# A cross-attention and ternary feed-forward kernel: the lead-in, one weight fetch and the tail put in another order

## The diff under test

It has these parts; the loop body of the later pairs stays as it is.

- **Warm-up:** 15 transposes, then the wait for the first context and `turn_ctx(0)`, then 6 more.
- **Wv:** it is loaded in two halves, the first ahead of the weights of pair 1, each with its own semaphore; `turn_wv(0)` and `turn_wv(1)` stand before `turn_k(0)`. `ctx_copy(0)` moves behind `square_k(0)` on ACT.
- **DVE in the lead-in:** the splitting of Wq(1) moves behind `k_norm(0)`, and `q_norm(0)` ahead of `k_lo(0)`.
- **POOL:** for pairs 0 and 1 queries and keys are normalized by calls of their own; for pair 1 `query_norms(1)` comes before `key_norms(1)`. A wait on ACT (ssek_done) goes with it.
- **Products:** product 2 goes to bT[1] and stands behind `turn_q(1)`; `turn_k(1)` waits for 3 emptied products. Products 3 and 4 stand at the end of step -1, and 5 to 7 in step 0 at the places of 4 to 6. ACT and DVE empty product 2 in step -1, ahead of `q_hi(1)` and `q_lo(1)`, and the rest in step 0. `attend(0, 0)` waits for 6.
- **W_fc:** its fetch stands behind the loads of pair 5, ahead of those of pairs 6 and 7; the wait for the 8 products moves with it.
- **Tail:** `up(0)` moves behind `attend(30, 0)`; `ln_rstd(8, 3)` moves on POOL behind the third addition into ha; the direct sums of tiles 14 and 15 move ahead of `down(14)`.

```diff
-        WARM = 26
+        WARM = [15, 6]
         wv_banks = [bO, bY, bS[0], bS[1]]
-        ww_banks = [bO, bY, bO, bY, bO, bY, bY, bY]
-
-        WW_FREE = [0, 0, 1, 2, 3, 4, 6, 7]
+        ww_banks = [bO, bY, bT[1], bO, bY, bO, bY, bY]
+
+        WW_FREE = [0, 0, 0, 1, 2, 4, 5, 7]
         wt_banks = [bB, bA, bB, bA]
...
+            load_wv(0)
             load_k(1)
             load_q(1)
-            sp.dma_start(Wvr[:, :, :], Wv.rearrange("p (h d) -> p h d", d=D)).then_inc(s_wv, 16)
+            load_wv(1)
...
                 load_k(n)
                 load_q(n)
-            sp.wait_ge(ww_done, PAIRS)
-            sp.dma_start(fpr[0].rearrange(flat3).rearrange("p (j d) -> p j d", j=HT),
-                         W_fc.rearrange("(j p) d -> p j d", p=P)).then_inc(s_ffn[0], 16)
+                if n == 5:
+                    sp.wait_ge(ww_done, PAIRS)
+                    sp.dma_start(fpr[0].rearrange(flat3).rearrange("p (j d) -> p j d", j=HT),
+                                 W_fc.rearrange("(j p) d -> p j d", p=P)).then_inc(s_ffn[0], 16)
...
+            def key_norms(n):
+                gp.wait_ge(sqk_done, n + 1)
+                gp.tensor_scalar(sse[:, UT:2 * UT], ss[:, UT:2 * UT], EPS * D, None, ALU.add).then_inc(ssek_done, 1)
+                gp.wait_ge(ssek_done, n + 1)
+                if n >= 1:
+                    gp.wait_ge(kn_done, n)
+                gp.tensor_tensor(rr[:, UT:2 * UT], sse[:, UT:2 * UT], mhalf[:, 0:UT], ALU.pow).then_inc(rk_done, 1)
+
+            def query_norms(n):
+                gp.wait_ge(sqq_done, n + 1)
+                gp.tensor_scalar(sse[:, 0:UT], ss[:, 0:UT], EPS * D, None, ALU.add).then_inc(sse_done, 1)
+                gp.wait_ge(sse_done, n + 1)
+                if n >= 1:
+                    gp.wait_ge(qn_done, n)
+                gp.tensor_tensor(rr[:, 0:UT], sse[:, 0:UT], mhalf[:, 0:UT], ALU.pow).then_inc(r_done, 1)
...
+            key_norms(0)
+            query_norms(0)
             split_k_hi(1)
             split_k_lo(1)
             ctx_low(0)
             split_q_hi(2)
             split_q_lo(2)
+            query_norms(1)
+            key_norms(1)
             for i in range(-1, STEPS):
-                if pair(i + 2):
+                if pair(i + 2) and i >= 0:
                     norms(i + 2)
                 if i + 3 < PAIRS:
...
-            ln_rstd(2 * B, B - 1)
...
+                if m == 2:
+                    ln_rstd(2 * B, B - 1)
...
+                if n == 2:
+                    act.wait_ge(ssek_done, n)
...
             square_k(0)
+            ctx_copy(0)
             ctx_hi(1, bS[1][:, :])
             ctx_hi(2, bS[0][:, KT * P:2 * KT * P])
             square_q(0)
+            wv_copy(0)
             act.wait_ge(s_gg, 1)
             k_hi(0)
-            for n in range(H // 4):
-                wv_copy(n)
+            wv_copy(1)
+            wv_copy(2)
+            wv_copy(3)
             q_hi(0)
...
             def turn_k(n):
                 pe.wait_ge(kn_done, n + 1)
+                if n == 1:
+                    pe.wait_ge(wwl_done, 3)
...
-                    pe.wait_ge(wwl_done, 5)
+                    pe.wait_ge(wwl_done, 6)
...
-            for _ in range(WARM):
+            for n in range(sum(WARM)):
+                if n == WARM[0]:
+                    pe.wait_ge(s_c[0], 16)
+                    turn_ctx(0, bS[0][:, 0:KT * P])
                 pe.transpose(bA[:, 0:P], ident[:, :], ident[:, :])
-            pe.wait_ge(s_c[0], 16)
-            turn_ctx(0, bS[0][:, 0:KT * P])
...
             queries(0)
+            pe.wait_ge(s_wv[0], 16)
+            turn_wv(0)
+            turn_wv(1)
             turn_k(0)
-            pe.wait_ge(s_wv, 16)
-            for n in range(H // 4):
-                turn_wv(n)
+            pe.wait_ge(s_wv[1], 16)
+            turn_wv(2)
+            turn_wv(3)
...
                     turn_w(3)
-                    up(0)
                 if pair(i):
                     attend(i, 0)
+                if i == STEPS - 2:
+                    up(0)
                 if i == STEPS - 1:
                     up(1)
                 if pair(i + 2):
                     turn_q(i + 2)
+                if i == -1:
+                    wv_wo(2)
...
-                if m == 2 * HT - 1:
-                    sums_f(1, h4[(2 * HT - 2) % 3], False, False)
-                    pe.wait_ge(h4_done, 2 * HT)
-                    sums_f(1, h4[(2 * HT - 1) % 3], False, True)
                 down(m)
...
                     sums_f(1, ha[:, 1, :], True, False)
+                    pe.wait_ge(h4_done, 2 * HT - 1)
+                    sums_f(1, h4[(2 * HT - 2) % 3], False, False)
+                    pe.wait_ge(h4_done, 2 * HT)
+                    sums_f(1, h4[(2 * HT - 1) % 3], False, True)
...
+            ctx_lo(1, bS[1][:, :])
+            ctx_lo(2, bS[0][:, KT * P:2 * KT * P])
+            k_norm(0)
             dve.wait_ge(s_wq[1], 16)
             dve.tensor_copy(Wqh[1], Wqr[1][:, :, :]).then_inc(wqh1_done, 1)
             dve.wait_ge(wqh1_done, 1)
             dve.tensor_tensor(Wql[1], Wqr[1][:, :, :], Wqh[1].bitcast(f32), ALU.subtract).then_inc(wql1_done, 1)
-            ctx_lo(1, bS[1][:, :])
-            ctx_lo(2, bS[0][:, KT * P:2 * KT * P])
-            k_norm(0)
+            q_norm(0)
             k_lo(0)
-            q_norm(0)
             q_lo(0)
```

More of the change, by code:

```diff
@@ L161, in xattn_ffn @@
         s_wk = [sem("s_wk0"), sem("s_wk1")]
-        s_wv = sem("s_wv")
+        s_wv = [sem("s_wv0"), sem("s_wv1")]
         s_wo = [sem("s_wo0"), sem("s_wo1")]
@@ L234, in xattn_ffn @@
         wql1_done = sem("wql1_done")
-        ssek0_done = sem("ssek0_done")
-        rk0_done = sem("rk0_done")
+        ssek_done = sem("ssek_done")
+        rk_done = sem("rk_done")
         f1_done = sem("f1_done")
@@ L314, in load_q, with load_wv @@
                              Wq.rearrange("(c p) n -> p c n", p=P)[:, :, p:p + 2 * D]).then_inc(s_wq[n % 2], 16)
+            def load_wv(m):
+                hs_ = slice(m * H // 2, (m + 1) * H // 2)
+                sp.dma_start(Wvr[:, hs_, :], Wv.rearrange("p (h d) -> p h d", d=D)[:, hs_, :]).then_inc(s_wv[m], 16)
             def load_wo(m):
@@ L597, in _ @@
             act.activation(Wqh[0], Wqr[0][:, :, :], ACT.Copy).then_inc(wqh0_done, 1)
-            ctx_copy(0)
             x_hi(1)
@@ L620, in _ @@
                 if i == 0:
-                    ww_hi(2)
                     ww_hi(3)
-                if i == 1:
-                    ww_hi(7)
+                    ww_hi(4)
                 if pair(i):
@@ L627, in _ @@
                 if i == 0:
-                    ww_hi(4)
+                    ww_hi(5)
                 if i == STEPS - 2:
@@ L635, in _ @@
                 if i == 0:
-                    ww_hi(5)
+                    ww_hi(6)
                 if pair(i):
@@ L643, in _ @@
                     ww_hi(1)
+                    ww_hi(2)
                 if pair(i + 2):
@@ L650, in _ @@
                 if i == 0:
-                    ww_hi(6)
+                    ww_hi(7)
                 if pair(i + 3):
@@ L812, in wv_wo @@
                     pe.wait_ge(wvt_done, 2)
-                if n >= 2:
+                if WW_FREE[n]:
                     pe.wait_ge(wwl_done, WW_FREE[n])
@@ L900, in _ @@
                 if i == 0:
-                    wv_wo(4)
+                    wv_wo(5)
                 if pair(i):
@@ L911, in _ @@
                 if i == 0:
-                    wv_wo(5)
+                    wv_wo(6)
                 if i == STEPS - 2:
                     turn_w(3)
-                    up(0)
                 if pair(i):
                     attend(i, 0)
+                if i == STEPS - 2:
+                    up(0)
                 if i == STEPS - 1:
@@ L934, in _ @@
                 if i == 0:
-                    wv_wo(6)
+                    wv_wo(7)
                 if pair(i + 2):
@@ L938, in _ @@
                 if i == -1:
-                    wv_wo(2)
                     wv_wo(3)
-                if i == 0:
-                    wv_wo(7)
+                    wv_wo(4)
                 if i == STEPS - 3:
@@ L1044, in k_norm @@
             def k_norm(n):
-                if n == 0:
-                    dve.wait_ge(rk0_done, 1)
-                else:
+                if n < 2:
+                    dve.wait_ge(rk_done, n + 1)
+                if n >= 1:
                     dve.wait_ge(kt_done, n)
@@ L1169, in _ @@
                 if i == 0:
-                    ww_lo(2)
                     ww_lo(3)
-                if i == 1:
-                    ww_lo(7)
+                    ww_lo(4)
                 if pair(i + 1):
@@ L1178, in _ @@
                 if i == 0:
-                    ww_lo(4)
+                    ww_lo(5)
                 if pair(i + 2):
@@ L1186, in _ @@
                 if i == 0:
-                    ww_lo(5)
+                    ww_lo(6)
                 if pair(i + 1):
@@ L1197, in _ @@
                     ww_lo(1)
+                    ww_lo(2)
```

(2 more changed lines are left out.)

## What the kernel has to compute

```python
# layer 1: cross-attention
xn = layernorm(x)
q = rmsnorm(xn @ Wq, gq);  k = rmsnorm(ctx @ Wk, gk);  v = ctx @ Wv     # per head
attn = softmax(q @ k.T / sqrt(128))
x = x + concat_heads(attn @ v) @ Wo
# layer 2: feed-forward with ternary weights (scale per group of 64)
h = relu(layernorm(x) @ tern(W_fc).T) ** 2
x = x + rms_norm(h) @ tern(W_proj).T
```

## The kernel as it stood

| | |
|---|---|
| time, median of 3 runs | 344.18 us (343.06 to 346.47) |
| the profiled execution | 344.1 us, span 342.0 us, 2.1 us around it |
| busy: PE, PEld | 322.7 us (94%), 313.6 us (92%) |
| busy: DVE, ACT, POOL | 268.2 us (78%), 267.5 us (78%), 209.3 us (61%) |
| mean granted clock | 0.993 |

### Its profile

The page is one execution under the profiler, slowest core; times in us unless marked ns, Lnnn a source line. Parts: engine busy times, 40 slices in busy tenths (PEclk is TensorE's granted clock), DMA queues, the critical chain, the costliest instruction groups (busy, mean ns, idle before and its releaser), DMA issues.

```text
span 342.0 us, 8028 instructions
## 1 busy us (share of the span) xinstructions
PE 322.7 (94%) x2610; PEld 313.6 (92%) x2610; DVE 268.2 (78%) x567; ACT 267.5 (78%) x1053; POOL 209.3 (61%) x303
## 2 busy tenths in 40 slices
PE   7789799799999999999999999999999999897994
PEld 6778699699999999999999999999999998795984
DVE  2557488677798987888898788888987877677973
ACT  3778687588888888888888888888888888576760
POOL 3775759655886666766656856666668552209651
PEclk9999999899999999999999999999999999999999
DMA  6961014400000000000000000000000000000003
GB/s 207 367 204 52 3 47 125 169 2 0 3 0 3 3 0 2 1 3 3 1 2 2 1 2 0 4 2 0 3 3 0 3 1 2 0 2 0 3 19 104
DMA packets 10392, 11.51 MB, mean 34 GB/s; under 512 B 752, under 2 KB 9968, under 8 KB 10224
## 3 DMA queue, kind: packets, MB, share of 16 engines
q1 hardware_dynamic: 10064, 11.01, 9.8%
q10 hardware_dynamic: 288, 0.00, 0.0%
HBM read 9.96 MB, written 1.05 MB: 32 GB/s over the span
## 4 chain that ended last, share of the span: by engine, by line
PE 77%; DVE 6%; issue 5%; POOL 5%; ACT 4%; DMA 2%; SPq 0%; POOLq 0%; DVEq 0%; ACTq 0%
PE bT L764 7%; PE bO L674 4%; PE bO L676 4%; PE bO L675 4%; PE bY L674 4%; PE bA L674 4%; PE bA L676 4%; PE bA L675 4%; PE bY L676 4%; PE bS L674 4%; PE bY L675 4%; PE bT L732 4%; PE bS L675 4%; PE bS L676 4%; PE bT L741 4%
## 5 line engine op out<-in xcount | busy, mean ns | idle before, releaser
L405 POOL TENSOR_SCALAR Pr<-Pr,rs 128x256 f32<-128x256 f32 x128 | 65.4, 523 | 58.9 <-DVE rs L1071 53.1
L538 ACT ACTIVATE Pr<-bS,nb 128x256 f32<-128x256 f32 x128 | 59.2, 472 | 0.0
L400 POOL TENSOR_TENSOR rr<-sse,mhalf 128x8 f32<-128x8 f32 x31 | 51.7, 1666 | 2.6
L1064 DVE TENSOR_REDUCE nb<-bS 128x2 f32<-128x512 f32 x64 | 44.1, 689 | 7.4 <-PE bS L676 3.8
L546 ACT ACTIVATE PTh<-bT 128x512 fp32r<-128x512 f32 x64 | 39.2, 615 | 13.1 <-PE bT L764 13.1
L1025 DVE TENSOR_TENSOR PTl<-bT,PTh 128x512 fp32r<-128x512 f32 x64 | 43.5, 680 | 3.4 <-ACT PTh L546 3.3
L552 ACT ACTIVATE Oh<-bO 128x256 fp32r<-128x256 f32 x64 | 25.4, 397 | 23.1 <-PE bO L676 22.9
L674 PE MATMUL bO<-PTh,ch 128*128 128x256 f32 x128 | 39.3, 307 | 3.5 <-DVE PTl L1025 2.4
L674 PE MATMUL bY<-WWh,Oh 128*128 128x256 f32 x128 | 41.3, 323 | 1.3 <-DVE WWl L1025 1.3
L1025 DVE TENSOR_TENSOR Ol<-bO,Oh 128x256 fp32r<-128x256 f32 x64 | 26.8, 419 | 18.1 <-ACT Oh L552 18.0
L764 PE MATMUL bT<-ident,Pr 128*128 128x128 f32 x256 | 38.4, 272 | 0.0
(11 more groups left out here) (202 smaller groups left out, 1137.1 us busy)
## 6 DMA issues: line engine op xcount, KB each, us to landing
Wqr<-in_L_xattn_Wq SPq DMA_DIRECT2D x8, 256.0 KB, 4.3
Wor<-in_L_xattn_Wo SPq DMA_DIRECT2D x2, 1024.0 KB, 9.8
Wkr<-in_L_xattn_Wk SPq DMA_DIRECT2D x8, 128.0 KB, 2.9
Wvr<-in_L_xattn_Wv SPq DMA_DIRECT2D x1, 1024.0 KB, 7.8
WvT<-in_L_ffn_W_fc SPq DMA_DIRECT2D x1, 1024.0 KB, 6.4
Wor<-in_L_ffn_W_proj SPq DMA_DIRECT2D x1, 1024.0 KB, 8.1
out<-xn SPq DMA_DIRECT2D x4, 256.0 KB, 2.1
xt<-in_x SPq DMA_DIRECT2D x1, 768.0 KB, 10.9
```

The lines of the kernel that those rows point to most:

```text
L400: gp.tensor_tensor(rr[:, :], sse[:, :], mhalf[:, 0:2 * UT], ALU.pow).then_inc(r_done, 1)
L405: last = gp.tensor_scalar(Pr[u][:, t, :], Pr[u][:, t, :], rs[u][:, t:t + 1], 1.0, ALU.mult, ALU.mult)
L538: last = act.activation(Pr[u][:, t, :], bS[u][:, t * SKV:(t + 1) * SKV], ACT.Exp, bias=nb[u][:, t:t + 1], scale=1.0, accum_out=su[u][:, t: ...
L1064: dve.tensor_reduce(nb[u][:, :], bS[u][:, :].rearrange("p (t k) -> p t k", t=QT), AX.X, ALU.max, negate=True).then_inc(nb_done[u], 1)
```

## Forecast, written ahead of the run

Bound by PE in later pairs (8.2 us each), by a chain of waits, no full engine, in the lead-in. 344.1 - 4.2 - 3.6 - 1.0 - 1.55 - 1.2 = 332.5 us; range 330.2 to 336.2.

## Measured

Run time went down by 2.9%.

The changed kernel takes 334.31 us (median of 6 runs, 333.35 to 335.73); the kernel before takes 344.35 beside it (6 runs). The ratio is 0.9705, 95% interval 0.966 to 0.975: faster, and 334.31 lies in the range, 1.8 us above the forecast. The profiled execution takes 333.35 us, with a span of 331.6 us: 10.4 us less span than before, and 0.35 us less around it.

The account below looks back on a forecast made before the run.

Parts of the forecast that it names:

- W_fc: Near 60 us: earlier fetch removes ACT's stall, PE's wait and the half-clock stretch; 4.2 us, bounds 3.9 to 4.4.
- rival 3: Near 60 us: another late arrival replaces W_fc and half of the 4.2 stays; 334.6 us, chance 0.06.
- The lead-in: Start to first scores of pair 2: these start at 38.7 instead of 42.30; 3.6 us, bounds 2.0 to 4.4.
- rival 1: Lead-in: third product's low part is 1.6 us late, delaying pair 1's keys; gain only 2.0, 334.1 us, chance 0.14.
- rival 4: Warm-up: its split leaves PE at 1.2 GHz up to 38 us; slower, 352 us, chance 0.03.
- Wq(2) later than 16.3: Lead-in: Wq(2) landing later than 16.3 us would show the forecast wrong; its transfer was waited for until 16.29.
- up(0): Tail, head of pair 30: up(0) fills PE's wait for a head's low part; 1.0 us, bounds 0.5 to 1.1.
- ln_rstd: Tail: POOL's additions run before the inverse deviation, so ACT and PE wait less; 1.55 us, bounds 0.6 to 2.0.
- late next: the normalization: Tail, ln_rstd: normalization, transposition and rounding of x's second half come late next; PE reaches them 1.6 us earlier.
- rival 2: Tail: POOL's additions hold up DVE's normalization, one more block costing 0.85 us; 333.4 us, chance 0.08.
- The last sums: Tail end: 8 sum products ahead of down(14) bring the scaling earlier; 1.2 us, bounds 0.6 to 1.4.
- the output half to be scaled is complete at 336.5: Tail end, last sums: this half's completion sets the scaling's start, at 336.5 instead of 337.73.

Follow-up runs that it names:

- W_fc back: Changed kernel with the fetch of W_fc behind the loads of all pairs again; 336.7 us, ratio 0.9775.
- norms joined: Changed kernel with one addition and one power over 8 columns for pair 1, behind its keys' squares, as before; 335.99 us, ratio 0.9744.
- sums apart: Changed kernel with the four sums over POOL's accumulated tiles ahead of block 13 of the down projection; 334.9 us, ratio 0.9719.
- changed kernel again: The changed kernel itself, unaltered, timed again on the same chip beside a kernel with three mends; 334.2 us, ratio 0.9696.
- fourth addition held back: Changed kernel with POOL's fourth addition waiting for the normalization of x's last tiles; 334.39 us, ratio 0.9688.
- sums back: Changed kernel with the last two sums of squares between the last two blocks of the down projection, as before; 334.95 us, ratio 0.9713.
- third order: Four sums ahead of block 13, 8 in a row later: changed kernel with this alone 334.9 us, with two further mends 334.2 us.
- W_fc alone: Kernel before with only the early fetch of W_fc; 340.05 us, ratio 0.9858.

## Review

### Why the prediction was right, and where it was off

The forecast held, because the two large terms were right.

**W_fc:** 4.2 forecast. From the first scores of pair 2 to the low part of one pair's keys far behind it is 278.21 - 42.30 = 235.91 us before and 270.48 - 38.69 = 231.79 after, 4.1 less. Alone the edit was worth 4.1 to 5.7; its undoing in the changed kernel cost 2.4 by the medians, which stays open. No other late arrival took its place (rival 3): the step takes 8.2 us. The line of the kernel before:

```profile
278.21 0.75 DVE L1058 SCALAR_TENSOR_TENSOR kl<-bT,gg,kh 128x512 fp32r<-128x512 f32 x1 [1.52 <-ACT kh L531]
```

**The lead-in:** 3.6 forecast, 3.61 in the profiles, and at equal landing of Wq(2) 3.8 (26.01 against 22.20). Of that the products' order makes 1.65 and the separate norms 0.6, each undone alone; the remaining 1.5 was not divided. The margin of 0.3 us at the third product held: rival 1 did not come about. Nor did rival 4: the granted clock is 1.00 in every window of the first 10 us, before and after.

Pair 0's queries came 0.6 us later than the walk said, and 0.4 of it is the length of their power, 1.45 us instead of 1.04, beside DVE's subtraction for Wq(1). In four other traces (W_fc back, norms joined, sums apart, changed kernel again) they stood at 14.14 to 14.28, as forecast. In the first trace it did not matter, as the landing of Wq(2), named as late next, took over.

One sign by which the forecast was to be wrong did show, Wq(2) later than 16.3: POOL began on it at 16.49 in the first trace. That an earlier landing would have brought anything there is not shown: with the start at 16.15 (fourth addition held back) PE's own work came last, and the first scores of pair 2 stood at 38.68, as against 38.69. A later landing does cost: POOL began between 16.15 and 17.50 us in the traces with the changed lead-in, and pair 2's first scores stood 22.17 to 22.21 us behind it in every one whose norms and products were the change's own, but for that earliest (22.53).

One reading of the prediction was off, without consequence: the second among PE's waits of the first 76 us is the 1.9 us at the start for POOL's identity, not the 1.7 for normalized queries.

**up(0):** 1.0 forecast. Undone it cost 0.91, and from the keys' low part to the head of pair 30 it is 293.78 - 278.21 = 15.57 us before and 285.12 - 270.48 = 14.64 after, 0.93 less.

Two terms of the tail failed. **ln_rstd** was put at 1.55 and measured 1.07. The step that failed is "late next: the normalization", which took the normalization at its old length: POOL's additions, now running ahead, ran into it and made it 2.53 us long. This is rival 2, given a chance of 0.08. Its mechanism is shown by the run with the addition held back, 0.73 us alone against 2.53 with two additions; on the path it cost 0.51 us, not the 0.85 of the rival. Without it the term would be 1.07 + 0.51 = 1.58, as forecast. By the Trainium skill (SBUF — State Buffer, "Who interferes with whom") DVE in its two-port modes and POOL lock each other out of a shared port pair for a whole instruction; the traces agree: 0.73, 1.71 before and 2.53 after can be read as no, one and two such blocks of 0.8 to 1.0 us.

**The last sums** were put at 1.2 with a lower bound of 0.6. The mean square did come 1.4 us earlier than the rest of the tail (11.04, against 9.68 at the first scaling). The step that failed is "the output half to be scaled is complete at 336.5": it took full clock for granted. At full clock the end of 5.58 us would make the term 1.03. The first trace kept 0.8 of it, the second trace of the same program lost 1.1, and over nine traces the edit is worth nothing (6.60 against 6.61). In runs whose clock stays full it may be worth its 1.0; the times do not separate it.

1.2 here and 0.5 at ln_rstd are 1.7 us, and the median stands 1.8 above the forecast. That the two agree so well is in part luck: the 0.35 us won outside the span were not in the forecast, and such small differences the runs cannot tell.

What lowers the clock in the last products is not settled. For the row of narrow products speak nine traces with 12 in a row, which show the fall ahead of the last product, and five with other orders, which do not. Against it speak the run with the sums back, where the fall comes 0.2 us behind the last product, so that only its place differs; the six runs with 12 in a row at a mean clock of 0.999 or 1.000; and the kernels of the third order, four of whose ten runs have a mean granted clock of 0.986 or 0.987, some 9 us at the lower level, in none of which a trace shows the place. The Trainium skill (TensorE: Matmul & The Clock Gate, "HAM oscillation") explains falls by idle gaps of PE. Here PE has one gap of some 0.2 us in the 5 us ahead of the fall, and the measurement decides. The Trainium skill says in Part 1 of the same page that the gate's observation runs free of the kernel's start. A fall at another place in each trace agrees with that.

### What to carry to other kernels

A wait that ends a chain is worth its own length plus what the work behind it loses at the lower clock: W_fc's 2.4 us of PE idling were worth 4.2 in the trace. Before a term is booked at the end of a program, ask which of two inputs will be last afterwards, and whether TensorE keeps its clock there: a fall among the last products can take back what the better order gave. Where single edits are worth less than the runs differ by, measure from landmark to landmark, and take more than one trace of the same program before believing a landmark near the end.

### What was not expected of the hardware

- In nine traces the granted clock fell to 0.50 though PE had one gap of some 0.2 us in the 5 us before, while 12 products of one column ran (2.7 us in a row) or up to 1.4 us behind them. No run settles whether these products are the cause.
- DVE's normalization of two tiles takes 0.73, 1.71 or 2.53 us by what POOL does beside it; POOL's power over 4 columns takes 1.04 us alone and 1.17 to 1.50 beside DVE's subtraction.
- The same fetch of W_fc (1 MB) landed in 5.3 to 7.5 us in the traces.
- The time around the span is 2.1 to 2.2 us in the three traces in which pair 1's norms are joined (before, W_fc alone, norms joined) and 1.75 to 1.9 in the others. No run here says why.
